# Graph block on one core: a larger scattered share of edge list 1, added after node stage 0, and edge list 2 ranked in pieces during layer 1 and dealt during layer 2

## The edit

The scattered part of list 1 grows from 96 to 112 columns, so 36 steps deal the rest and not 38. What was dealt is kept in `held_idx`, and the scattered part is added to it behind node stage 0 (`add_scattered`); GpSimd's own DMA queue reads the scattered table back. List 2 is loaded at the end of node stage 0. It is ranked in pieces, one at the end of each of VectorE's groups of layer 1 (`list_2_beside`), with small matmuls of TensorE at four of the groups, and it is dealt beside the groups of layer 2. Layer 1's groups are written out one by one on TensorE and VectorE; layer 2 keeps its loop of two passes. `list_1` does for list 1 what `ranks(0)` and `places(0)` did. The buffers of list 2's ranking lie in `region_b`.

```diff
-    SCATTERED = 96
+    SCATTERED = 112
...
+            load_list(0, src, dst)
...
-            for r in range(RING):
-                sp.wait_ge(s_scattered[r], 16 * SCATTERED // RING)
-            sp.dma_start(slots_, slot_tab.rearrange("(p t) d -> p t d", p=128)).then_inc(s_slots, 16)
...
+                if l == 0:
+                    load_list(1, ffn_edges[1, :], ffn_edges[0, :])
...
+            for r in range(RING):
+                pool.wait_ge(s_scattered[r], 16 * SCATTERED // RING)
+            nc.gpsimd.dma_start(slots_, slot_tab.rearrange("(p t) d -> p t d", p=128)).then_inc(s_slots, 16)
...
-                        if l == 0:
+                        if l == 1:
...
-            count_tiles(1)
...
-                if l == 0:
+                if l == 1:
...
-                with pe.Fori(0, IT1) as it:
+                def groups(it):
                     for r in range(R1):
                         g = it * R1 + r
                         at = node_tiles(tmap[0], g * G + G, G)
                         transposed_S(e["S"], e["tr"], S16[:, (r + 2) % RB1, :, :], r % 2, g + 3)
                         fetch_q((r + 1) % 2, at, g + 2)
                         add_up(e, r % 2, g, r % RB1)
-                        if l == 0 and r // SPREAD < STEPS and r % SPREAD == SPREAD - 1:
+                        if l == 0 and g == COUNTED + 2:
+                            count_edges(1)
+                        if l == 0 and g == COUNTED + 6:
+                            count_tiles(1)
+                        if l == 0 and g == MAPPED - 2:
+                            count_past(1)
+                        if l == 1 and r // SPREAD < STEPS and r % SPREAD == SPREAD - 1:
                             half = r // SPREAD % 2
                             deal_step(1, slots2, hot_other2[0:P2, half, :, :], hot_part2[0:P2, half, :, :], hotT2[0:P2, half, :, :], it * STEPS + r // SPREAD, 1)
                 if l == 0:
+                    for it in range(IT1):
+                        groups(it)
+                else:
+                    with pe.Fori(0, IT1) as it:
+                        groups(it)
                     close_slots(1, slots2)
...
-                if i == 0:
-                    dve.wait_ge(s_slots, 16)
-                    own.did(v.scalar_tensor_tensor(idx[i][:, 0:T], bank(banks[0])[:, 0:T], float(MID), slots_[:, :, 0], ALU.add, ALU.add))
-                    own.did(v.scalar_tensor_tensor(loc[i][:, 0:T], bank(banks[1])[:, 0:T], -1.0, slots_[:, :, 1], ALU.add, ALU.add))
-                    return
-                own.did(v.tensor_scalar(idx[i][:, 0:T], bank(banks[0])[:, 0:T], float(MID), None, ALU.add))
+                own.did(v.tensor_scalar(held_idx if i == 0 else idx[i][:, 0:T], bank(banks[0])[:, 0:T], float(MID), None, ALU.add))
                 own.did(v.tensor_scalar(loc[i][:, 0:T], bank(banks[1])[:, 0:T], -1.0, None, ALU.add))
+            def add_scattered():
+                dve.wait_ge(s_slots, 16)
+                own.did(v.tensor_tensor(idx[0][:, 0:T1], held_idx, slots_[:, :, 0], ALU.add))
+                own.did(v.tensor_tensor(loc[0][:, 0:T1], loc[0][:, 0:T1], slots_[:, :, 1], ALU.add))
+                own.wait()
...
-            dve.wait_ge(s_lists, 64)
-            ranks(0)
-            places(0)
...
+            def list_2_beside(g):
+                P, J, T, s = P2, J2, T2, D_[1]
+                key, p_, t_, c_ = place[1], part_of[1][:, 0:J], kt[1][:, 0:J], tcol[1][:, 0:J]
+                hot_p, cnt_p = hot[1], counts[0:P, 0:NT * J]
+                HOT, SCAN, PLACE, SUM, LAST = 5, COUNTED - NT, MAPPED + 1, MAPPED + 1 + NT, MAPPED + 1 + NT + 8
+                assert HOT + 13 <= SCAN and LAST + 3 < IT1 * R1
+                own.wait()
+                if g == 1:
+                    dve.wait_ge(s_lists, 64)
+                    own.did(v.tensor_copy(key, key_i[1][:, :]))
+                if g == 2:
+                    part_number(1, p_, key)
+                if g == 3:
+                    own.did(v.scalar_tensor_tensor(t_, p_, -float(NT), key, ALU.mult, ALU.add))
+                if HOT <= g < HOT + 13:
+                    for b in range(2 * (g - HOT), min(2 * (g - HOT) + 2, NT)):
+                        own.did(v.tensor_scalar(hot_p[:, b * J:(b + 1) * J], t_, float(b), None, ALU.is_equal))
+                if SCAN <= g < SCAN + NT:
+                    of_tile = slice((g - SCAN) * J, (g - SCAN + 1) * J)
+                    own.did(v.tensor_tensor_scan(cnt_p[:, of_tile], hot_p[:, of_tile], hot_p[:, of_tile], 0.0, ALU.add, ALU.max))
+                if g == COUNTED:
+                    v.tensor_copy(cnt[0:P, :], by_tile(cnt_p)[:, :, J - 1]).then_inc(s["cnt"], 1)
+                if g == COUNTED + 4:
+                    dve.wait_ge(s["total"], 1)
+                    tiles_needed(1)
+                if g == COUNTED + 8:
+                    dve.wait_ge(s["base"], 1)
+                    own.did(v.tensor_copy(ends[:, :], up_to[1]))
+                    own.did(v.tensor_scalar(base[0:P, :], bases[1], -1.0, None, ALU.add))
+                if g == COUNTED + 9:
+                    slots_past(1)
+                if g == COUNTED + 10:
+                    own.did(v.tensor_scalar(other_end[1][:, 0:J], pay_i[1][:, :], -float(MID), None, ALU.add))
+                    own.did(v.tensor_scalar(p_, p_, 1.0, None, ALU.add))
+                if g == MAPPED:
+                    dve.wait_ge(s["map"], 1)
+                    own.did(v.tensor_copy(tmap[1][0:1, 0:T], maps[1]))
+                if PLACE <= g < PLACE + NT:
+                    b = g - PLACE
+                    of_tile = slice(b * J, (b + 1) * J)
+                    own.did(v.scalar_tensor_tensor(cnt_p[:, of_tile], cnt_p[:, of_tile], base[0:P, b:b + 1], hot_p[:, of_tile], ALU.add, ALU.mult))
+                if SUM <= g < SUM + 8:
+                    of_columns = slice(32 * (g - SUM), min(32 * (g - SUM) + 32, J))
+                    own.did(v.tensor_reduce(key[:, of_columns], cnt_p.rearrange("p (b j) -> p j b", b=NT)[:, of_columns, :], AX.X, ALU.add))
+                if g == LAST:
+                    column_number(c_, key)
+                if g == LAST + 1:
+                    own.did(v.scalar_tensor_tensor(lane[1][:, 0:J], c_, -128.0, key, ALU.mult, ALU.add))
+                if g == LAST + 2:
+                    for a, none in ((tcol[1], -1.0), (part_of[1], 0.0), (lane[1], 0.0), (other_end[1], 0.0)):
+                        own.did(v.memset(a[:, J2:JD], none))
...
+            dve.wait_ge(s_lists, 32)
+            list_1()
...
-            ranks(1)
...
-                    places(1)
-                    for a, none in ((tcol[1], -1.0), (part_of[1], 0.0), (lane[1], 0.0), (other_end[1], 0.0)):
-                        own.did(v.memset(a[:, J2:JD], none))
-                    own.wait()
+                    add_scattered()
...
-                with dve.Fori(0, IT1) as it:
+                def groups(it):
...
-                        beside = l == 0 and r // SPREAD < STEPS
+                        beside = l == 1 and r // SPREAD < STEPS
...
+                        if l == 0:
+                            list_2_beside(g)
...
+                    for it in range(IT1):
+                        groups(it)
+                else:
+                    with dve.Fori(0, IT1) as it:
+                        groups(it)
+                if l == 1:
                     keep_slots(1, (6, 7))
```

More of the change, by code:

```diff
@@ L127, in parts @@
                 at += n
-        part_of, kt, pay, pos, tcol, key1, pay1, key2, pay2, column, past = parts(
-            region_c, J1, J1, J1, J1, J1, J1, J1, J2, J2, T1, T1)
+        part_of, kt, pay, pos, tcol, key1, pay1, column, past = parts(
+            region_c, J1, J1, J1, J1, J1, J1, J1, T1, T1)
+        column_i = column.bitcast(i32)
+        hot2, place2, kt2, past2, key2, pay2 = parts(region_b, 3200, 256, 128, T1, J2, J2)
+        past = [past[0:NT - 1, :], past2[0:NT - 1, :]]
         key_i = [key1[0:P1, :].bitcast(i32), key2[0:P2, :].bitcast(i32)]
         pay_i = [pay1[0:P1, :].bitcast(i32), pay2[0:P2, :].bitcast(i32)]
-        column_i = column.bitcast(i32)
-        past = past[0:NT - 1, :]
+        kt = [kt[0:P1, :].bitcast(f16), kt2[0:P2, :].bitcast(f16)]
         cend = sb("cend", [128, NT + 1])
@@ L160, in graph_block_kernel @@
         tcol = [tcol[0:P1, :], tcol2[0:P2, :]]
-        lane = [kt[0:P1, :].bitcast(f16)[:, J1:2 * J1], lane2[0:P2, :].bitcast(f16)]
+        lane = [kt[0][:, J1:2 * J1], lane2[0:P2, :].bitcast(f16)]
         other_end = [pay[0:P1, :].bitcast(f16)[:, 0:J1], pay2_16[0:P2, :].bitcast(f16)]
@@ L188, in graph_block_kernel @@
         rden = rden.rearrange("p (t h) -> p t h", t=NT)
-        hot2, place2 = parts(region_k[:, CH * D + NT * H:], NT * J2 // 2, J2)
         hot = [region_b[0:P1, 0:NT * J1 // 2].bitcast(f16), hot2[0:P2, :].bitcast(f16)]
-        place = [pos[0:P1, :], place2[0:P2, :]]
+        place = [pos[0:P1, :], place2[0:P2, 0:J2]]
```

(80 more changed lines are left out.)

## The computation

```python
def gt_layer(edge_index, embeds, qT, kT, vT, ln_s, ln_b):     # twice, list 1
    rows, cols = (edge_index[0], edge_index[1])
    q = (embeds[rows] @ qT).reshape(-1, HEAD, hd)
    k = (embeds[cols] @ kT).reshape(-1, HEAD, hd)
    v = (embeds[cols] @ vT).reshape(-1, HEAD, hd)
    expAtt = jnp.exp(jnp.clip(jnp.einsum('ehd,ehd->eh', q, k), -10.0, 10.0))
    attNorm = jax.ops.segment_sum(expAtt, rows, num_segments=n)[rows]
    att = expAtt / (attNorm + 1e-08)
    agg = jax.ops.segment_sum((att[..., None] * v).reshape(-1, d), rows, num_segments=n)
    return layernorm(agg + embeds) * ln_s + ln_b
# gate of the experts, list 2 (ffn edges)
h = (x_flat @ W_gat).reshape(M, HEADS, NUM_EXPERTS)
e = jax.nn.leaky_relu(a_src[src] + a_dst[dst], negative_slope=0.2)
ee = jnp.exp(e - segment_max(e, dst)[dst])
agg = segment_sum(h[src] * (ee / segment_sum(ee, dst)[dst])[:, :, None], dst) + b_gat
```

## Baseline

| | |
|---|---|
| median of 3 executions | 2283.85 us (2275.67 to 2284.85) |
| profiled execution: its time, its span | 2285.35 us, 2283.5 us |
| mean granted TensorE clock | 0.80 of full speed |
| busy: TensorE, VectorE, ScalarE, GpSimd | 65%, 76%, 36%, 56% |
| list 1 ranked and placed | until 74.0 us |
| list 1 dealt, 38 steps | 74.1 to 208.8 us |
| node stage 0 begins on VectorE | 266.85 us |
| first gather of layer 1, of layer 2 | 366.10 us, 1000.61 us |
| one GpSimd gather, mean | 1.02 us (832 of them) |

### One profiled run, no edit

One profiled execution on the slowest core, in us unless ns is written; L12 is line 12 of the kernel. 1 busy time (PEld: TensorE's weight loads), 2 busy tenths in 40 slices (PEclk: granted clock), 3 DMA queues, 4 the chain that ended last, 5 costly groups with the idle time before them and its releaser, 6 DMA issues. The chain is left out here.

```text
span 2283.5 us, 36114 instructions
## 1 busy us (share of the span) xinstructions
PE 1489.4 (65%) x9242; PEld 1278.2 (56%) x9243; DVE 1730.0 (76%) x4155; ACT 816.9 (36%) x2298; POOL 1278.3 (56%) x1215
## 2 busy tenths in 40 slices
PE   0696085667666767366666556663599898888870
PEld 0353054566656666235555556562489887887760
DVE  8996628888878888746666667666659999997568
ACT  0696043333333333231111111111267767763320
POOL 0588104777777777037777777771047777770000
PEclk9998577988879877687777787775679999998555
DMA  4000012333333333233333333334102121226213
GB/s 97 1 2 2 8 34 79 100 97 100 100 101 98 103 99 96 18 101 101 100 100 101 101 100 100 101 98 101 57 18 44 35 44 35 41 38 164 57 34 113
DMA packets 70758, 166.67 MB, mean 73 GB/s; under 512 B 24353, under 2 KB 33555, under 8 KB 70334
## 3 DMA queue, kind: packets, MB, share of 16 engines
q0 software_dynamic: 51968, 112.20, 19.8%
q1 hardware_dynamic: 17846, 49.31, 7.6%
q10 hardware_dynamic: 770, 3.20, 0.4%
HBM read 138.15 MB, written 26.37 MB: 72 GB/s over the span
## 5 line engine op out<-in xcount | busy, mean ns | idle before, releaser
L429 POOL DMA_INDIRECT region_k<-kv_tab,idx x832 | 849.2, 1021 | 462.4 <-issue 215.7
L734 PE MATMUL PS<-ident,region_x 128*125 128x128 bf16 x848 | 111.9, 266 | 401.1 <-DVE region_x L1154 401.1
L1198 DVE TENSOR_TENSOR region_a<-PS,region_k 128x512 f32<-128x512 f32 x208 | 143.6, 690 | 260.5 <-DMA region_k<-kv_tab,idx 177.5
L445 POOL DMA_INDIRECT region_c<-gate_tab,idx x280 | 289.6, 1034 | 85.2 <-issue 67.6
L734 PEld LDWEIGHTS PS<-ident,region_x 128*125 128x125 bf16 x848 | 80.9, 163 | 449.5 <-DVE region_x L1154 448.7
L767 PE MATMUL PS<-region_c,region_v 125*128 x1680 | 316.7, 348 | 0.5 <-ACT region_v L544 0.5
L743 PE MATMUL PS<-region_v,region_x 128*125 128x136 f32 x1664 | 311.6, 347 | 0.0
L743 PEld LDWEIGHTS PS<-region_v,region_x 128*125 128x125 f32 x1664 | 294.3, 255 | 0.0
L767 PEld LDWEIGHTS PS<-region_c,region_v 125*128 125x128 f32 x1680 | 279.9, 251 | 0.8 <-issue 0.8
L553 ACT ACTIVATE region_v<-att 128x32 f32<-128x32 f32 x208 | 47.7, 229 | 647.9 <-DVE att L1206 647.9
L1172 DVE TENSOR_TENSOR region_x<-PS,region_x 125x136 f32 x832 | 242.3, 291 | 18.6 <-PE PS L743 7.9
(11 more groups left out here) (237 smaller groups left out, 2513.8 us busy)
## 6 DMA issues: line engine op xcount, KB each, us to landing
region_k<-kv_tab,idx POOLq DMA_INDIRECT x832
expert_tab<-region_k SPq DMA_DIRECT2D x25, 448.0 KB
region_a<-expert_tab SPq DMA_DIRECT2D x13, 448.0 KB
kv_tab<-region_b SPq DMA_DIRECT2D x10, 560.0 KB
region_c<-gate_tab,idx POOLq DMA_INDIRECT x280
region_x<-in_x SPq DMA_DIRECT2D x1, 2800.0 KB
x_tab<-region_x SPq DMA_DIRECT2D x5, 560.0 KB
region_x<-x_tab SPq DMA_DIRECT2D x1, 2800.0 KB
```

The costliest lines, as they stand in the source:

```text
L429: nc.gpsimd.indirect_dma_start(out=kv[:, g % RB1, j, :], out_offset=None, in_=kv_tab, in_offset=bass.IndirectOffsetOnAxis(ap=idx[0][:, g * ...
L445: nc.gpsimd.indirect_dma_start(out=GAT[:, c, :], out_offset=None, in_=gate_tab, in_offset=bass.IndirectOffsetOnAxis(ap=idx[1][:, c:c + 1], ...
L734: last = nc.tensor.transpose(bank16(par)[0:S_.shape[2], j * 128:(j + 1) * 128], S_[:, j, :], ident16[:, :])
L1198: o.did(v.tensor_tensor(prod[:, :, :], bank(2 + par).rearrange("p (j d) -> p j d", j=G), kv[:, rb, :, 0:D], ALU.mult))
```

## A guess before measuring

VectorE's chain was taken to bound the time up to layer 1, GpSimd's gathers both edge layers. 60 us before node stage 0 plus 5 us behind it gave 2284 - 65 = 2219; predicted 2218 us, range 2200 to 2236.

## On the chip

New time over old: 0.9719, so faster.

The kernel takes 2217.61 us (2214.42 to 2223.33, four executions) against 2284.35 us in the same comparison: a ratio of 0.9719, 95% interval 0.9698 to 0.9739. The profiled executions have spans of 2221.5 and 2283.5 us, 62.0 us apart. One execution in the experiments, of the kernel in which list 2 alone is moved, took 2575.42 us at a granted clock of 0.55, against 0.79 to 0.81 in its three others, and is left out of the figures.

What follows compares the result with a forecast made beforehand.

Steps and rivals of the forecast that it cites:

- The wait for the scattered slots ahead of node stage 0: On VectorE's chain before node stage 0: the wait of 33.07 us was to go.
- The ranking of list 2 ahead of the node stage and its placing behind it: Ahead of layer 1: ranking, from 242.9 to 266.85, leaves VectorE's chain; placing no longer holds the first gather, 5 us.
- Sixteen more scattered columns: Dealing of list 1 on VectorE: ends two of 38 steps sooner, 3.5 us each, 7 us.
- The longer scattered part: Scatters of list 1: 112 at 1.75 us end at 270, before node stage 0 ends near 297; no cost.
- The work ahead of layer 1: Start to first gather of layer 1: 60 us up to node stage 0 plus 5 us behind it, 65 us shorter.
- both layers keep their length: Edge layers 1 and 2: ranking pieces weigh no more than the departing dealing, and layer 2 bears that dealing; no change.
- 80 or so: GpSimd's gathers set the pace in both edge layers: about 80 in 105 us in each.
- The prediction's way to a slower kernel: Layer 2: dealing lengthens TensorE's and VectorE's chain past the gathers, 0.75 us in 104 groups, 2297 us; slower 0.03.

Runs made afterwards that it cites:

- a second kernel with 112 columns and the same head: The kernel after without the dealing of list 2 beside layer 2's groups, its slots filled from list 1's columns: 2207.54 us, ratio 0.9685.

## Review

### Why the prediction was right in its sum and wrong in one term

The main cause is that layer 1 begins 67.7 us sooner, its first gather at 298.39 instead of 366.10 us, because three pieces of work left VectorE's chain ahead of it:

- The wait for the scattered slots ahead of node stage 0, 33.07 us, was said to vanish. It fell to 2.80 us, a wait for TensorE's last dealing step. In the kernel before with nothing changed but the scattered part added behind the node stage, the first gather came 28.7 us sooner and the kernel took 2253.85 us against 2280.47. This step was right.
- The ranking of list 2 ahead of the node stage and its placing behind it were said to give 24 and 5 us. With list 2 moved into the layers and nothing else changed, the wait for the scattered slots left in, the first gather came 27.9 us sooner. This step was right too.
- Sixteen more scattered columns were said to save two dealing steps, 7 us. With 96 columns instead of 112 the changed kernel took 2224.80 us instead of 2217.61, and its first gather came 4.2 us later (7.1 later than in a second kernel with 112 columns and the same head). Right in direction and near in size.
- The longer scattered part was said to end at 270 us, in time for a node stage that would end near 297. Its read-back was issued at 260.77 and it was added at 282.07 without a wait. It went faster than thought, in part since a scatter takes 1.44 us in the mean beside the dealing and 1.19 beside the node stage.

The first two parts are not a plain sum. Alone they brought the first gather forward by 28.7 and 27.9 us, 56.6 in all; together, with 96 columns still, by 63.5 (302.60 instead of 366.10). With list 2's move alone, the dealing of list 1 ended 3.0 us sooner (205.7 instead of 208.8), 1.1 of it because the ranking of list 1 waits for the load of list 1 alone and starts at 7.20 instead of 8.27; but VectorE still waited for the scattered part until 241.2 us (241.8 before), which takes 2.4 of the 3.0 back. With the late addition alone, the node stage was 3.5 us shorter, but the placing of list 2 still held the first gather, 12.5 us behind ScalarE's last copy and not 9.2. That makes some 5 of the 6.9 us; the rest stays open.

The work ahead of layer 1 was put at 65 us shorter and became 67.7 shorter: 61.6 up to the start of the node stage, where 60 was forecast (0.9 of it from the earlier start of list 1's ranking, at 7.35 instead of 8.27 us, which no term had), 4.0 between ScalarE's last copy and the first gather, where 5 was, and 2.1 in the node stage, where nothing was forecast. From VectorE's first instruction to ScalarE's last copy that stage took 88.0 us instead of 90.1, at a granted TensorE clock of 0.77 instead of 0.70 of full speed.

The step that failed is "both layers keep their length". It was read from two windows of 105 us of the kernel before as "80 or so" gathers in each. They have 78 in 81.34 us busy with the dealing and 80 in 80.68 us without, 1.043 and 1.009 us a gather: the sign of the price stood there, though not its size, since other windows of the layer with the dealing have 79 and 80. Over the 416 gathers of a layer it can be sized: layer 2 went from 547.08 to 553.93 us when the dealing came to it, and with the dealing of list 2 left out of the kernel it took 547.85 us. Layer 1, which lost the dealing and got the ranking, gave back only 1.8 us (553.08 to 551.32). So the layers took back 5.1 us of the gain, a term that was put at zero.

Its mechanism is in the mean gather. In every trace the layer with the dealing has 1027 to 1036 ns and the layer with nothing beside it 1014 to 1016; from 1014 to 1030 ns in layer 2, 16 ns x 416 = 6.7 us, is the 6.9 us of the stretch. That the predicted 2218 us lies 0.4 us from the measured 2217.61 is luck: the work ahead of layer 1 gave 2.7 us more than its term, the layers cost 5.1 that were not counted, and the medians are 66.7 us apart where the profiled executions are 62.0, that of the kernel after being the slowest of its four. Errors of a few microseconds cancelled.

The prediction's way to a slower kernel, that VectorE's and TensorE's chain with the dealing would outlast the gathers in layer 2, where the clock was lower, did not come about. What GpSimd waited for in layer 2 of the kernel after (in all us, times, the longest) shows that the next gather starts 0.3 us after the last throughout, as in layer 1:

```profile
POOL region_k L439 <- issue: 111.5, 366, 0.3
POOL region_k L439 <- DVE region_v L1300: 14.9, 49, 0.3
```

What was lost there was lost in the gathers themselves. The lower clock didn't stay with layer 2 either: over whole layers the granted clock was 0.83 in layer 1 and 0.75 in layer 2 before, 0.76 and 0.82 after, and 0.75 in both with the dealing left out. It was higher wherever the dealing was.

### What to carry to other kernels

An addition, a read-back or a preparation that only a later stage needs can wait until that stage's start; what it is worth is the idle time that it ended on the chain. Pieces that lie one behind the other on one engine add up only as far as no later wait swallows what an earlier one gave: two parts worth 28.7 and 27.9 us alone were worth 63.5 together. Work put beside a loop that another engine paces is cheap but not free: measure the pacing engine's mean instruction over the whole loop, with and without the guest, and not its count in a short window. Moving a guest from one such loop to the next moves its price along.

### What the runs showed of the hardware

GpSimd's indirect DMA instructions are longer while VectorE works on certain operations. The scatters of list 1 as groups, in the kernel before while list 1 is dealt, then while VectorE waits, and last in the kernel after beside the node stage:

```profile
L418 POOL DMA_INDIRECT slot_tab<-region_v x69 | 99.1, 1436 | 21.0 <-issue 20.4 <-DMA slot_tab<-region_v 0.6
L418 POOL DMA_INDIRECT slot_tab<-region_v x19 | 22.5, 1186 | 5.8 <-issue 5.5 <-DMA slot_tab<-region_v 0.3
```

```profile
L425 POOL DMA_INDIRECT slot_tab<-region_v x36 | 42.8, 1189 | 11.0 <-issue 10.4 <-DMA slot_tab<-region_v 0.6
```

The strongest case is in the kernel whose only change is the late addition. There list 2 is ranked while the scatters still run, and one scatter lasts 13.87 us, from 0.6 us after the start of VectorE's scan, whose two inputs are one array in SBUF, to 1.0 us after its end; the next takes 1.18 us again:

```profile
219.66 13.49 DVE L965 TENSOR_TENSOR_SCAN region_a<-region_k 128x6400 f32<-128x6400 f16 x1
```

```profile
220.28 13.87 POOL L415 DMA_INDIRECT slot_tab<-region_v  x1 [0.30 <-issue]
234.45 1.18 POOL L415 DMA_INDIRECT slot_tab<-region_v  x1 [0.30 <-issue]
```

The change cuts this scan into 25 pieces of 256 columns, of 0.68 us each.

In layer 2 of the kernel after, the gathers were sorted by the VectorE operation that they overlap (a gather can overlap several):

```
VectorE operation            tensor inputs in SBUF   gathers   mean us   over 1.1 us
L1300 TENSOR_TENSOR values   two                     110       1.186     63%
L1236 TENSOR_TENSOR one-hot  two                     112       1.086     37%
L956  TENSOR_TENSOR dealing  two                      34       1.254     82%
L948  TENSOR_TENSOR dealing  two                      37       1.067     35%
L952  TENSOR_SCALAR dealing  one                     237       1.013     18%
L1254 TENSOR_TENSOR sums     one, one in PSUM        270       1.047     26%
L1281 TENSOR_TENSOR products one, one in PSUM        125       0.988     12%
L1284 TENSOR_REDUCE logits   one                     141       0.972      8%
L1289 TENSOR_SCALAR clip     one                      88       0.949      0%
none                                                  15       0.948      0%
```

Two gathers of the timeline show it, one across L1300 and one across L1284:

```profile
1101.97 1.30 POOL L439 DMA_INDIRECT region_k<-kv_tab,idx  x1 [0.30 <-issue]
...
1102.79 0.68 DVE L1300 TENSOR_TENSOR region_v<-region_k,region_v 128x512 f32<-128x512 f32 x1
...
1104.83 0.95 POOL L439 DMA_INDIRECT region_k<-kv_tab,idx  x1 [0.30 <-issue]
1105.03 0.67 DVE L1284 TENSOR_REDUCE logit<-region_a 128x32 f32<-128x512 f32 x1
```

So the dealing's dearest operations for GpSimd are the products with two inputs in SBUF (L956), not the comparisons with one (L952), which are more. This is an overlap in the traces; no run took one operation away alone. The Trainium skill, "GPSIMD Engine Reference", section Specifications, says that GpSimd shares its SBUF interfaces with VectorE and contends with VectorE instructions that have two SBUF inputs or run in a two-port mode. The trace agrees on the two inputs (1.186 us in the mean beside L1300 against 0.972 beside L1284).

The node stage was a little quicker in the kernel after, and the clock with it. In the kernel before, TensorE was busy for 9.08 of the 62 us ahead of it (205 to 267 us) at a granted clock of 0.59, and the stage then had 0.70 and took 90.1 us; in the kernel after it was busy for 4.23 of the 6 us ahead (199 to 205 us) at 1.00, and the stage had 0.77 and took 88.0 us. That a quiet TensorE ahead of the stage is the cause is not shown: in the kernel with the late addition alone it was busy for 2.96 of the 26 us ahead (212 to 238 us) at 0.58, and the stage had 0.77 all the same and took 86.6 us.
